# Layer norms of a pipelined two-block transformer kernel: statistics by token tile, separate steps for power, bias and output scaling, transposes turned tile by tile

**Profile.** One profiled execution on the slowest core, in us unless ns is written; L12 is line 12 of the kernel. 1 busy time (PEld: TensorE's weight loads), 2 busy tenths in 40 slices (PEclk: granted clock), 3 DMA queues, 4 the chain that ended last, 5 costly groups with the idle time before them and its releaser, 6 DMA issues.

```text
span 2415.1 us, 36966 instructions
## 1 busy us (share of the span) xinstructions
PE 2223.5 (92%) x14784; PEld 1331.7 (55%) x14784; DVE 1402.0 (58%) x2828; ACT 987.9 (41%) x1649; POOL 347.4 (14%) x463
## 2 busy tenths in 40 slices
PE   5889999999999999999999999999999999999876
PEld 2355556564555656456574655657465565746453
DVE  4366557475665746566575665657566564754432
ACT  1425153443525444352544535354352534435231
POOL 1000021202002120200212011020201202020201
PEclk7679999999999999999999999999999999999987
DMA  6313021030301203030130203012030311200000
GB/s 186 105 36 88 12 75 40 28 81 26 91 10 64 53 21 88 21 97 10 43 75 21 88 12 101 14 39 79 21 88 12 88 27 38 71 21 1 18 1 9
DMA packets 82475, 120.72 MB, mean 50 GB/s; under 512 B 15360, under 2 KB 38080, under 8 KB 82304
## 3 DMA queue, kind: packets, MB, share of 16 engines
q1 hardware_dynamic: 80000, 109.96, 16.7%
q0 software_dynamic: 2304, 8.39, 1.0%
HBM read 75.32 MB, written 41.94 MB: 49 GB/s over the span
## 4 chain that ended last, share of the span: by engine, by line
PE 73%; DVE 16%; ACT 5%; issue 2%; POOL 1%; DVEq 1%; SPq 1%; DMA 0%; ACTq 0%; POOLq 0%
PE bank L1308 11%; PE bank L1071 7%; PE acc L1189 6%; PE bank L1241 5%; PE bank L1228 5%; DVE negm L895 4%; PE wide L1126 4%; PE wide L1172 4%; DVE stats L847 3%; PE bank L1256 3%; PE wide L1200 3%; PE bank L1060 3%; PE bank L1147 3%; PE bank L1246 3%; PE bank L1260 2%; PE bank L1257 2%
## 5 line engine op out<-in xcount | busy, mean ns | idle before, releaser
L734 ACT ACTIVATE probs<-wide 128x1024 f32<-128x1024 f32 (+3 forms) x512 | 331.9, 702 | 308.6 <-PE wide L1177 306.7
L895 DVE TENSOR_REDUCE negm<-wide 128x2 f32<-128x768 f32 (+3 forms) x352 | 384.4, 1121 | 34.9 <-PE wide L1134 31.4
L618 POOL TENSOR_TENSOR rstd<-ve,neg_half 128x4 f32<-128x4 f32 x96 | 101.0, 1052 | 2026.8 <-DVE ve L852 2026.8
L1172 PE MATMUL wide<-q_st,k_st 50*128 50x512 f32 (+3 forms) x1024 | 199.0, 412 | 23.2 <-ACT probs L734 17.9
L1189 PE MATMUL acc<-probs,v_sa 128*32 128x512 f32 (+3 forms) x2048 | 197.0, 458 | 8.1 <-DVE weighed_sb L926 8.1
L1126 PE MATMUL wide<-k_st,q_st 48*128 48x128 f32 (+3 forms) x1024 | 183.1, 411 | 19.0 <-DMA k_st<-d_k 9.7
L1172 PEld LDWEIGHTS wide<-q_st,k_st 50*128 50x128 f32 x1024 | 104.2, 190 | 163.0 <-ACT probs L734 81.9
L1060 PE MATMUL bank<-ident,xh 128*128 128x128 f32 x640 | 121.7, 308 | 68.0 <-DVE xh L863 65.9
L902 DVE TENSOR_REDUCE negm<-bank 128x8 f32<-128x512 f32 x128 | 82.3, 685 | 153.5 <-PE bank L1147 153.5
L1126 PEld LDWEIGHTS wide<-k_st,q_st 48*128 48x128 f32 x1024 | 90.5, 199 | 116.5 <-issue 72.9
L1256 PE MATMUL bank<-wff_hi,gT_hi 128*128 128x256 f32 x512 | 149.2, 291 | 0.0
(11 more groups left out here) (163 smaller groups left out, 4163.5 us busy)
## 6 DMA issues: line engine op xcount, KB each, us to landing
q_st<-d_q SPq DMA_DIRECT2D x192, 128.0 KB, 3.3
k_st<-d_k SPq DMA_DIRECT2D x192, 128.0 KB, 3.6
d_q<-parts SPq DMA_DIRECT2D x64, 256.0 KB, 2.0
d_k<-parts SPq DMA_DIRECT2D x64, 256.0 KB, 2.0
xh<-in_x_dram SPq DMA_DIRECT2D x16, 512.0 KB, 4.0
xs<-in_x_dram SPq DMA_DIRECT2D x16, 512.0 KB, 3.9
out_dram<-gates POOLq DMA_DIRECT2D x16, 512.0 KB, 3.4
gates<-in_L_xattn_Wff_dram SPq DMA_DIRECT2D x2, 1024.0 KB, 6.9
```

The source lines that it names most:

```text
L734: act.activation(probs[:, st % 2, 2 * pr:2 * pr + 2, kb * P:T], ps[:, :, 0:T - kb * P], ACT.Exp, scale=ATT_SCALE).then_inc(S["exp_done"], 1)
L895: dve.tensor_reduce(negm[:, qb, h:h + 2 * per].rearrange("p (m e) -> p e m", e=2), ps[:, :, 0:per * w].rearrange("p a (h w) -> p a h w", w ...
L1172: pe.matmul(ps[:, i, 0:T - kb * P], k_st[64 * i:64 * i + SA_KM, m, kb * P:kb * P + P], q_st[64 * i:64 * i + SA_KM, m, kb * P:T], start=Tru ...
```

**Old kernel.**

- time, median of three runs: 2417.61 us
- profiled execution, its own time: 2416.78 us
- its span in the profile: 2415.1 us
- TensorE matmul busy: 2223.5 us (92%)
- VectorE busy: 1402.0 us (58%)
- ScalarE busy: 987.9 us (41%)
- GpSimd busy: 347.4 us (14%)
- chain of work that ended last: TensorE 73%, VectorE 16%, ScalarE 5%

**Computes.**

```python
# block L0, 16 heads of 16
x = x + self_attn(layer_norm(x, g1, b1), Wqkv, Wproj_sa, bproj_sa)       # causal
x = x + cross_attn(layer_norm(x, g2, b2), cond, Wq_ca, Wkv_ca, Wproj_ca, bproj_ca)
h = layer_norm(x, g3, b3)
x = x + gelu(h @ Wff1 + bff1) @ Wff2 + bff2
# block L1, prev_states = x, input_tokens = ctx
tok = input_tokens @ W_proj + b_proj
attn = softmax(prev_states @ tok.T / sqrt(256))
routed = attn @ tok
...  # layer norms of the state and of routed, gates u and r, candidate n, update
return _ln(new_state, g_out, beta_out)
```

**Patch.**

- Five norms take their statistics in smaller pieces: ln2 and ln3 after each of the two halves of the residual, psn after each of the four tiles, ln1 as four steps, inn as one step that waits for its tiles one by one in the order in which they are written. The power on GpSimd is a step of its own (`rstd`).
- ScalarE copies the new state from its two banks to SBUF (`new_out`), and the output norm's statistics and norm read that copy; before, VectorE read the banks.
- The adding of the projection biases on GpSimd is a step of its own (`bias_b`, `bias_c`), and so is the output scaling (`finish`), now in four steps of one tile, the store with the last.
- A turn goes tile by tile: for each token tile, the transposes of both feature halves into two banks; before, all four tiles of one half, then those of the other.
- ln1's input has a tile of its own, and its load waits for the turn of the batch before it alone.
- Several steps stand elsewhere in the order: ln1's turn stands before the first cross-attention scores, psn's norm ahead of two score units, the context keys at the end of the turn before, the context values early in the turn, the max unit after psn's turn now after inn's turn.

```diff
@@ -102,7 +102,7 @@
         ve_of = sb("ve", [P, len(NORMS), NT])
         rstd_of = sb("rstd", [P, len(NORMS), NT])
         xh = sb("xh", [P, NT, D])
-        x_ln = xh
+        x_ln = sb("x_ln", [P, NT, D])
         hT_a = sb("hT_a", [P, NF, T])
         hidden_sb = hT_a
         psnT = hT_a
@@ -203,14 +203,14 @@
             return [("P", "max", u) for u in range(lo, hi)]
 
         ORDER = (
-            steps_of("Aload_ctx Bproj.0 Bproj.1 Bln2_stat Bk2") + attend(0, 1) + steps_of("Fnew Ffin_stat") + attend(1, 2)
-            + steps_of("Bln2_norm") + attend(2, 4) + steps_of("Ffin_norm")
-            + steps_of("Bln2T Pload_p Bq2 Bv2") + attend(4, 5) + steps_of("Bmax2.0")
-            + attend(5, 6) + steps_of("Bmax2.1") + attend(6, 7) + steps_of("Bmax2.2")
-            + attend(7, 8) + steps_of("Bmax2.3 Bsplit2") + attend(8, 9) + steps_of("Pln1_stat")
-            + attend(9, 10) + steps_of("Bnegm2 Pln1_norm") + attend(10, 11) + steps_of("Bst2.0 Bst2.1 Pln1T BtokT Pq Bpv2.0 Bpv2.1 Bst2.2 Bst2.3 Bnorm2.0 Bnorm2.1")
+            steps_of("Pload_p Aload_ctx Bproj.0 Bln2_stat.0 Bproj.1 Bln2_stat.1 Bln2_rstd") + attend(0, 1) + steps_of("Fnew") + attend(1, 2) + steps_of("Bv2")
+            + steps_of("Bln2_norm Bbias_b Ffin_stat.0 Ffin_stat.1 Ffin_rstd") + attend(2, 4)
+            + steps_of("Bln2T Ffin_norm") + attend(4, 5) + steps_of("Bq2 Bmax2.0 Pln1_stat.0 Ffinish.0")
+            + attend(5, 6) + steps_of("Bmax2.1 Pln1_stat.1 Ffinish.1") + attend(6, 7) + steps_of("Bmax2.2 Pln1_stat.2 Ffinish.2")
+            + attend(7, 8) + steps_of("Ffinish.3 Bmax2.3 Bsplit2 Pln1_stat.3 Pln1_rstd") + attend(8, 9) + steps_of("BtokT")
+            + attend(9, 10) + steps_of("Bnegm2") + attend(10, 11) + steps_of("Pln1_norm Pln1T Bst2.0 Bst2.1 Pq Bpv2.0 Bpv2.1 Bst2.2 Bst2.3 Bnorm2.0 Bnorm2.1")
             + attend(11, 12) + steps_of("Bpv2.2 Bnorm2.2 Bpv2.3 Bnorm2.3")
-            + attend(12, 13) + steps_of("Pk Pprepare.0 Pstack0") + attend(13, 14) + steps_of("Bproj2.0 Bproj2.1 Bln3_stat Aprepare.1") + attend(14, 15) + steps_of("Bln3_norm")
+            + attend(12, 13) + steps_of("Pk Pprepare.0 Pstack0") + attend(13, 14) + steps_of("Bproj2.0 Bln3_stat.0 Bproj2.1 Bln3_stat.1 Bln3_rstd Aprepare.1") + attend(14, 15) + steps_of("Bln3_norm Bbias_c")
             + attend(15, 18) + steps_of("Pstack1 Pload_rest Btable_gelu Pv.0 Bln3T Pv.1 Bff1.0"))
         at = 0
         for f in range(1, NFF):
@@ -220,21 +220,21 @@
         ORDER += steps_of("Btable_exp")
         for t in range(NT):
             hi = at + 1 + (t < NT - 1)
-            ORDER += steps_of(f"Bff2.{t}") + maxes(at, hi)
+            ORDER += steps_of(f"Bff2.{t} Bpsn_stat.{t}") + maxes(at, hi)
             at = hi
-        for text, more in (("BxT Bpsn_stat", 1), ("Broute", 2), ("Bpsn_norm Btok BrouteT", 0), ("BpsnT", 1),
-                           ("Brouted Bra.0 Binn_stat", 1), ("Bra.1 Binn_norm", 1), ("BinnT Aload_x", 0), ("Brb.0", 1),
-                           ("Brb.1", 1), ("Bu.0", 2), ("Psplit Bu.1 Pnegm", 0)):
+        for text, more in (("Bpsn_rstd BxT Btok", 1), ("Broute Bpsn_norm", 2), ("BrouteT BpsnT", 0),
+                           ("Brouted Bra.0 Binn_stat Binn_rstd", 1), ("Bra.1 Binn_norm", 1), ("BinnT Aload_x", 1), ("Brb.0", 1),
+                           ("Brb.1", 1), ("ActxT Bu.0 Psplit Bu.1 Pnegm Ak2", 0)):
             hi = min(at + more, NMAX)
             ORDER += steps_of(text) + maxes(at, hi)
             at = hi
-        ORDER += steps_of("Bn.0 Bn.1 Abias_a Aready ActxT")
+        ORDER += steps_of("Aready Bn.0 Bn.1 Abias_a")
 
         ORDERS = {"fill1": (
-            steps_of("Pload_p Aload_ctx Aload_x") + attend(0, 3) + steps_of("Pln1_stat") + attend(3, 4)
+            steps_of("Pload_p Aload_ctx Aload_x") + attend(0, 3) + steps_of("Pln1_stat.0 Pln1_stat.1 Pln1_stat.2 Pln1_stat.3 Pln1_rstd") + attend(3, 4)
             + steps_of("Pln1_norm") + attend(4, 6) + steps_of("Pln1T Pq") + attend(6, 7) + steps_of("Pk") + attend(7, 8)
             + steps_of("Pstack0") + attend(8, 18) + steps_of("Pstack1 Aprepare.1 Pv.0 Pv.1") + maxes(0, NMAX)
-            + steps_of("Psplit Pnegm Abias_a Aready ActxT"))}
+            + steps_of("Psplit Pnegm Abias_a Aready ActxT Ak2 Av2"))}
 
 
 
@@ -283,8 +283,8 @@
             ("gelu_done", NFF), ("gelu_hi", NFF), ("gelu_lo", NFF), ("x3_done", NT),
             ("rmax_done", 1), ("rbias_done", 1), ("rexp_done", NT), ("rtotal_done", 1), ("rden_done", 1),
             ("routeT_done", 1), ("routed_done", NT), ("tr_done", NF), ("tu_done", NF), ("rp_done", NF),
-            ("cand_done", NF), ("diff_done", NF), ("step_done", NF), ("new_done", NF), ("gained", 1),
-            ("y_done", 1),
+            ("cand_done", NF), ("diff_done", NF), ("step_done", NF), ("new_done", NF), ("new_out", 2), ("gained", NT),
+            ("y_done", NT),
         ]:
             sem(name, per)
         sem("y_stored", 16)
@@ -310,7 +310,7 @@
             "routeT": [(("routeT", 0), ("routeT_done", 1))],
             "routed": [(("routed", i), ("routed_done", 2 * i + 2)) for i in range(2)],
             "innT": [(("innT", f), ("inn_done", f + 1)) for f in range(NF)],
-            "new": [(("new", i), ("fin_norm", 2 * i + 2)) for i in range(2)],
+            "new": [(("new", i), ("new_out", i + 1)) for i in range(2)],
         }
         for g in range(NG):
             BANK_OF["pv2", g] = [(("pv2", g), ("pv2_turned", g + 1))]
@@ -491,10 +491,7 @@
                 if now.phase == "fill0":
                     return
 
-                if now.phase == "fill1":
-                    sp.wait_ge(S["h1"], n("h1", b, 0))
-                else:
-                    sp.wait_ge(S["h2"], n("h2", now.batch("B"), NF))
+                sp.wait_ge(S["h1"], n("h1", b, 0))
                 sp.dma_start(x_ln[:, :, :], x_v[b[0] + b[1]]).then_inc(S["x_in"], 16)
 
             def load_ctx(b, _):
@@ -630,23 +627,20 @@
                     last.then_inc(S[done], 1)
                 return step
 
-            def finish(b, _):
-
-                pool.wait_ge(S["fin_norm"], n("fin_norm", b, NT))
-                for t in range(NT):
-                    last = pool.tensor_tensor(y_sb[:, t, :], y_sb[:, t, :], gout_row[:, :], ALU.mult)
-                last.then_inc(S["gained"], 1)
-                pool.wait_ge(S["gained"], n("gained", b, 1))
-                for t in range(NT):
-                    last = pool.tensor_tensor(y_sb[:, t, :], y_sb[:, t, :], bout_row[:, :], ALU.add)
-                last.then_inc(S["y_done"], 1)
-                pool.wait_ge(S["y_done"], n("y_done", b, 1))
-                pool.dma_start(out_v[b[0] + b[1]], y_sb[:, :, :]).then_inc(S["y_stored"], 16)
-
-            run(pool, now, {**{f"{ln}_stat": root(ln) for ln in NORMS},
+            def finish(b, t):
+
+                pool.wait_ge(S["fin_norm"], n("fin_norm", b, t + 1))
+                pool.tensor_tensor(y_sb[:, t, :], y_sb[:, t, :], gout_row[:, :], ALU.mult).then_inc(S["gained"], 1)
+                pool.wait_ge(S["gained"], n("gained", b, t + 1))
+                pool.tensor_tensor(y_sb[:, t, :], y_sb[:, t, :], bout_row[:, :], ALU.add).then_inc(S["y_done"], 1)
+                if t == NT - 1:
+                    pool.wait_ge(S["y_done"], n("y_done", b, NT))
+                    pool.dma_start(out_v[b[0] + b[1]], y_sb[:, :, :]).then_inc(S["y_stored"], 16)
+
+            run(pool, now, {**{f"{ln}_rstd": root(ln) for ln in NORMS},
                             "bias_a": bias(xs, bproj_sa_row, "x_res_in", 16, "x_biased"),
-                            "ln2_norm": bias(xs, bproj_ca_row, "ln2_norm", NT, "x1b_done"),
-                            "ln3_norm": bias(xs, bff2_row, "ln3_norm", NT, "x2b_done"), "fin_norm": finish})
+                            "bias_b": bias(xs, bproj_ca_row, "ln2_norm", NT, "x1b_done"),
+                            "bias_c": bias(xs, bff2_row, "ln3_norm", NT, "x2b_done"), "finish": finish})
             pool.wait_ge(S["y_stored"], n("y_stored", (0, B), 0))
 
 
@@ -797,7 +791,14 @@
                 ps = full(act, now, ("n", f))
                 act.activation(cand[:, f, :], ps[:, :], ACT.Tanh, bias=col("b_n", f)).then_inc(S["cand_done"], 1)
 
+            def new_out(b, _):
+                for i in range(2):
+                    ps = full(act, now, ("new", i))
+                    act.activation(y_sb[:, 2 * i:2 * i + 2, :], ps[:, :].rearrange("p (t d) -> p t d", t=2), ACT.Copy)\
+                       .then_inc(S["new_out"], 1)
+
             run(act, now, {
+                "new": new_out,
                 "ln1T": turned("ln1T", hT_a, "h1", "g1", "b1"),
                 "q": high("q", "k"), "k": high("k", "q"), "q2": queries2,
                 "v": values, "ctxT": ctx_turned, "v2": values2, "tokT": tokens_turned,
@@ -829,22 +830,18 @@
                .then_inc(consts_dve, 1)
             now = Now()
 
-            def new_state(t):
-                _, k, _, _ = PLACE[now.phase, ("new", t // 2)]
-                return bank[k][:, (t % 2) * D:(t % 2) * D + D]
-
```

(41 more changed lines are left out.)

**Effect.** The edit saved 3.5% of the run time.

The kernel after takes 2330.78 us (median of four runs, 2329.07 to 2333.65) against 2416.96 us before: ratio 0.9654, 95% interval 0.9626 to 0.9682. The profiled execution of the kernel after has a span of 2331.9 us, 83.2 us less than before.

A forecast was written before the change was run, and what follows sets the result against it. In the loop TensorE was taken as the bound, busy 1518.1 of 1589 us. Gains of 27 us over thirteen turns, less 5 for ScalarE's copies, plus 4 at the ends, made 26 us: 2417.6 to 2392 us, range 2366 to 2420.

The forecast's parts named there:

- The change removes no matmul, so it can win only part of that idle time.: TensorE in the loop: idle 70.9 us between 500 and 2089 us, 6.4 us a turn; only part of it winnable.
- 1.8 of the 2.5 us a turn in TensorE's wait for the norms.: TensorE's wait at the norms' transposes, 28.0 us in the loop or 2.5 us a turn: 1.8 us a turn to go.
- Two transposes were to cover one tile of the norm: Norms' transposes, tile by tile: two transposes (0.55 us) were to cover the norm of one tile (0.42 us).
- The wait that comes once a turn at the cross-attention queries: TensorE's once-a-turn wait at the projection, 0.25 us a turn: to go, as q2 now stands behind an attention step.
- A charge of 0.4 us a turn for ScalarE's two extra copies: ScalarE in the loop: two more copies between the exponentials, near 0.69 us each, charged 0.4 us a turn, 5 us.
- 4 us saved at the ends.: The two ends of the kernel: earlier statistics and scaling should save about 4 us.
- The way to the other side: ScalarE's second copy at each turn ends 0.69 us later, holding up TensorE: 55 us more, 2447 us; slower given 0.12.

**Why the prediction fell short.**

The direction was right and the size wrong: 2392 us, 2366 to 2420 us, was forecast, a gain of 26 us, and 86 us were won.

The main cause of the measured gain is that two thin stretches of TensorE (a few us in which it works and waits by turns) in each turn of the loop were closed, at the norm of the routed tokens (inn) and around the first norm (ln1), and that this saved both the waits and TensorE's clock. With the two parts of the change that concern these norms, and none of the others, the kernel took 2334.1 us against 2330.8 us for the whole change; taken out of the changed kernel one at a time, they gave back 35.0 and 37.1 us (39 and 43 us by the ratios to the kernel before, which drifted by some us between the sets of runs).

**"The change removes no matmul, so it can win only part of that idle time."** This is the step that failed: it put the change in TensorE's busy time at nothing. The granted clock of 0.98 was read as a constant. It was 1.00 with one or two falls in each turn of the loop: at inn's turn (the transposes of the routed tokens' norm) TensorE was busy 1.94 of 4 us, and then ran some 3.5 or some 7 us at 0.50, 1.2 GHz, on products that were needed. Over thirteen turns the same matmuls took 1768.4 us before and 1724.7 us after, 43.7 of the 75.1 us saved there, and TensorE ran 89 us at 0.50 before and 3 us after; the draining gave 9.4 us more busy time back (clock 0.88 to 0.92). The Trainium skill, "TensorE: Matmul & The Clock Gate", section "HAM oscillation — how this bites in real kernels", describes a loop that loses its warm clock anew in every pass, each time behind one long wait for a transfer. The trace agrees that the clock is lost anew in each of the thirteen turns, but not that it takes one long wait: here no single wait was longer than 0.92 us in the stretch before the fall.

That the falls cost what they seem to, two things show. With useless transposes in the same waits, TensorE ran 34 us at 0.50 in the profiled turns instead of 89 us while nothing else started earlier; the time fell by 0.5%, 2409.4 to 2398.8 us, as filler and longer waits took part of the gain back. And fifteen executions of the kernel before, the same program each time, range from 2399.5 us at a mean granted clock of 0.956 to 2418.8 us at 0.946: 0.01 of the clock goes with some 19 us. By that rate the rise from 0.950 to 0.968 is worth some 35 us (an estimate); the two profiles have 49.4 of 83.2 us as busy time.

So clock and waits each carry about half. Of the 35.4 us by which inn's part alone shortened the thirteen turns 16.4 us were busy time, and of the 37.2 us that ln1's part added 17.2 us; taken out of the changed kernel, inn's part gave back 30.0 us there, 11.3 us of it busy time, and ln1's 38.2 us, 18.9 us of it busy time. How much the earlier norms would be worth at an unchanged clock was not tried.

**1.8 of the 2.5 us a turn in TensorE's wait for the norms.** Near: between 500 and 2089 us it fell from 28.0 to 3.8 us, 2.2 us a turn. The way there was partly luck. Two transposes were to cover one tile of the norm, 0.55 against 0.42 us, both taken from the last drain. Inn's tiles take 0.81 us in the loop, and the transposes of the drain ran at a granted clock of 0.69 (eight in 2.21 us, 1.16 us at full clock), so a pair does not cover a tile: a wait of 0.29 us is left in the kernel after. What closed the rest is that the norm now starts 1.5 us before TensorE arrives (1090.74 against 1092.20 us), where it started with its arrival before (1124.95 and 1124.97 us); that statistics start earlier was forecast, but without a price. The wait that comes once a turn at the cross-attention queries (0.25 us) went, as forecast.

**A charge of 0.4 us a turn for ScalarE's two extra copies, which were to hold up the attention scores.** Nothing of it at the place named: the wait for the exponentials fell from 10.4 to 2.0 us in that stretch. In the kernel before it came mostly from two attention steps near ln1 with nothing between them, and the token projection now fills that place. Other waits are new: 12.0 us for the turn of the routing weights, 7.6 us for the first cross-attention maxima, about 1.7 us a turn together. All of TensorE's idle time went from 6.4 to 4.0 us a turn, where 4.8 us were forecast. (A turn of the loop is 142.5 us long before, 1851.9 / 13, and not 144.5; the sum hardly changes by it.)

**4 us saved at the ends.** The draining took 12.4 us less, mostly by the clock, and the filling 4.3 us more, 8.1 us in all.

**The way to the other side** (transposes made tile by tile fill both banks only at their end, so ScalarE's second copy comes late: 55 us more, or 2447 us after the gain of 26) was a true mechanism with a size that was partly luck: with all norms transposed tile by tile and nothing else changed, the kernel took 2452.9 us against 2409.4 us, 43.5 us more. Besides ScalarE's late copies (0.8 and 0.85 us a turn of the loop at two places) a wait of 1.7 us a turn for the second bank, held by the token values, carries it, and that one was not foreseen. In the changed kernel the new order of the steps takes these waits away.

**What to carry to other kernels.**

Where a profile shows a mean granted clock a little under 1.00, look for the place in each pass of the loop at which it falls: the thin stretch ahead of it costs its own idle time and part of the dense work behind it. Close it with work that is due anyway, and start the chain that it waits for earlier; filler alone won 0.5%, the two together, at both places of this loop, 3.1%. A change in a step's shape (here both banks at once) and the order of the steps around it are one change: the shape alone cost 1.8%.

**What the runs showed of the hardware.**

VectorE's norm of one tile takes twice as long while GpSimd adds a bias. The norm's instructions of the kernel before (min/median/max ns): first the norms ln2, ln3 and psn, then inn, beside which GpSimd's bias for the next residual runs in the loop:

```profile
L863 DVE TENSOR_SCALAR xh<-xs,mv,rstd x192: 400/406/415, 161.0 to 2362.1; 128x256 f32<-128x256 f32 x192
...
L863 DVE TENSOR_SCALAR xh<-gates,mv,rstd x64: 407/807/810, 269.9 to 2373.1; 128x256 f32<-128x256 f32 x64
...
2372.16 1.38 DVE L863 TENSOR_SCALAR xh<-gates,mv,rstd 128x256 f32<-128x256 f32 x4 [1.12 <-POOL rstd L618]
...
1017.23 2.77 POOL L629 TENSOR_TENSOR xs<-xs,bproj_ca_row 128x256 f32<-128x256 f32 x4
```

In the loop all 52 tiles of inn took 803 to 810 ns. In the last drain, where GpSimd adds no bias, four took 1.38 us together (third row). Over the same time the four tiles of VectorE and the four of GpSimd took 2.99 and 2.91 us, one of each in 0.73 to 0.75 us. GpSimd was hardly held up: four tiles of a bias take 2.77 us alone (last row). The Trainium skill, "SBUF — State Buffer", section "Terms", says that the two engines arbitrate for a shared pair of ports and that the one that loses is blocked for the other's whole instruction. The trace agrees that VectorE is held up tile by tile, but not that one instruction wholly excludes the other: 1.38 and 2.77 us one after the other would be 4.15 us, and both were done within 3.1 us. The doubling is there after the change too (810 ns); no run moved the bias away, so what it costs now was not tried.

The clock fell behind a stretch in which TensorE was half busy, without one long gap, and the same place fell in some turns of the loop and not in others: ln1's in four of thirteen turns of the kernel before, in six of thirteen with inn's part alone.
